# Gating weights carried in the rows and applied at the down product, with the final sum on VectorE

### Which function is being tuned?

```python
x = x + attention_0(layernorm(x), ctx, masks)
h = layernorm(x)                                     # layer 0: 8 experts, hidden size 512
scores, idx = top_k(h @ Wg.T, 2); scores = softmax(scores)
x = x + sum_k scores[:, k] * (silu(h @ W1[idx_k]) @ W2[idx_k])
x = x + attention_1(layernorm(x), ctx)               # rotary embedding, local window
h = layernorm(x)                                     # layer 1: 8 experts, hidden size 176
p = softmax(h @ gate_w.T); idx = top_k(p + gate_b, 2); w = p[idx]
x = x + sum_k w[:, k] * expert(h, idx_k) + shared_expert(h)
# expert(h): silu((h @ w1 + b1) * (h @ w3 + b3)) @ w2 + b2
```

### What was edited?

The rows have room for four words behind their 128 features; the first holds the result's index, and the second now holds the gating weight. In layer 1 VectorE writes the weights there in `choose`. In layer 0 it computes them for each group of batches in `place`, with an exponential on ScalarE (`second_exp`), and the computation over all 32 batches behind the loop is removed. When VectorE copies a routed down product out of PSUM, it multiplies it by the weight of the tile's rows. A load into one of the eight tile buffers, where the buffer last held a routed tile, also waits until that tile's down product has been copied. ScalarE's scalings (`weigh`) are removed in both places. In `combine` the eight loads no longer wait for one another, each chunk has a semaphore of its own, the stores follow all loads, and VectorE makes the additions.

```diff
         def take_results(j):
-            pool.wait_ge(weighted, j + 1)
+            pool.wait_ge(results_in[j % 2], 32 * (j // 2) + 32)
...
-        def weigh(j):
...
+        def second_exp(g):
+            size = GROUPS[g][1]
+            act.wait_ge(shift_ready, g + 1)
+            nc.scalar.activation(gap[:, 1, 0:size], gap[:, 0, 0:size], ACT.Exp).then_inc(prob_ready, 1)
...
-            if rope and k % 2 == 0 and live(k + 8):
-                weigh((k + 8) // 2)
...
+            if not rope and k - 1 in CHOOSE_AT[0]:
+                second_exp(CHOOSE_AT[0].index(k - 1))
...
         if not rope:
-            act.wait_ge(shift_ready, 1)
-            nc.scalar.activation(top[:, 1, :], top[:, 0, :], ACT.Exp).then_inc(prob_ready, 1)
             fill_up(act, range(E // 2))
...
+            if not rope:
+                V.tensor_tensor(gap[:, 0, 0:size], topv[:, b0:b0 + size, 1], topv[:, b0:b0 + size, 0], ALU.subtract).then_inc(shift_ready, 1)
             if rope:
                 do(V.tensor_tensor(posk[:, :, 0:size, :], chosen, prob[:, 0:size, :].unsqueeze(1).broadcast_to([128, 2, size, E]), ALU.mult))
-                do(V.tensor_reduce(st["wsel"][1][:, :, b0:b0 + size], posk[:, :, 0:size, :], AX.X, ALU.add))
+                do(V.tensor_reduce(out_rows[:, at:at + size, :, D + 1].rearrange("p b k -> p k b"), posk[:, :, 0:size, :],
+                                   AX.X, ALU.add))
...
         def place(g, taken):
-            b0, size, _ = GROUPS[g]
+            b0, size, at = GROUPS[g]
+            if not rope:
+                first, second = (out_rows[:, at:at + size, c, D + 1] for c in range(2))
+                dve.wait_ge(prob_ready, g + 1)
+                do(V.tensor_scalar(gap[:, 0, 0:size], gap[:, 1, 0:size], 1.0, None, ALU.add))
+                do(V.reciprocal(first, gap[:, 0, 0:size]))
+                V.tensor_tensor(second, gap[:, 1, 0:size], first, ALU.mult)
...
-        wsel = st["wsel"][layer]
         steps.wait(dve)
-        if not rope:
-            do(V.tensor_tensor(top[:, 0, :], topv[:, :, 1], topv[:, :, 0], ALU.subtract))
-            dve.sem_inc(shift_ready, 1)
-            dve.wait_ge(prob_ready, 1)
-            do(V.tensor_scalar(top[:, 0, :], top[:, 1, :], 1.0, None, ALU.add))
-            do(V.reciprocal(wsel[:, 0, :], top[:, 0, :]))
-            do(V.tensor_tensor(wsel[:, 1, :], top[:, 1, :], wsel[:, 0, :], ALU.mult))
...
     def load(sp, n):
         s, i = n % U, routed(n)
         wait(sp, xsT_ready, n - (U - 1))
         if routed(n - U) is not None:
             wait(sp, xi_copied, noted_before(n - U + 1))
+            wait(sp, ys_ready, n - U + 1)
...
         def load_results(c):
-            wait(sp, results_in, 32 * c)
             for k in range(2):
                 sp.dma_start(yg[:, k, c * U:(c + 1) * U, :], ...
-                             [:, c * U:(c + 1) * U, :]).then_inc(results_in, 16)
+                             [:, c * U:(c + 1) * U, :]).then_inc(results_in[c], 16)
...
         for c in range(CH):
             load_results(c)
-            if c > 1:
-                store(c - 2)
-        store(CH - 2)
-        store(CH - 1)
+        for c in range(CH):
+            store(c)
...
-        def take_results(c, half):
-            pool.wait_ge(weighted, 2 * c + (half + 1))
-            y = [yg[:, k, c * U + half * HU:c * U + (half + 1) * HU, :] for k in range(2)]
-            nc.gpsimd.tensor_tensor(y[0], y[0], y[1], ALU.add).then_inc(summed, 1)
-            pool.wait_ge(summed, 2 * c + (half + 1))
-            pool.wait_ge(ys_ready, slot_of((c + 1) * U - 1) + 1)
-            xb = x[:, c * U + half * HU:c * U + (half + 1) * HU, :]
-            nc.gpsimd.tensor_tensor(xb, xb, y[0], ALU.add).then_inc(x_done, 1)
...
-        def weigh(t):
...
         def y_copy(n):
             if routed(n) is not None:
                 wait(dve, ys_out[n % U], 16 * sent_before(n))
                 dve.wait_ge(yp_ready, n + 1)
-                V.tensor_copy(ys[:, n % U, :], yp).then_inc(ys_ready, 1)
+                dve.wait_ge(xs_in[n % U], 16 * (n // U) + 16)
+                V.tensor_scalar(ys[:, n % U, :], yp, xs[:, n % U, D + 1:D + 2], None, ALU.mult).then_inc(ys_ready, 1)
...
+        if two:
+            for c in range(CH):
+                dve.wait_ge(results_in[c], 32)
+                for half in range(2):
+                    b0 = c * U + half * HU
+                    dve.wait_ge(ys_ready, slot_of(b0 + HU - 1) + 1)
+                    xb = x[:, b0:b0 + HU, :]
+                    steps.then(dve, V.tensor_tensor(xb, xb, yg[:, 0, b0:b0 + HU, :], ALU.add))
+                    V.tensor_tensor(xb, xb, yg[:, 1, b0:b0 + HU, :], ALU.add).then_inc(x_done, 1)
```

More of the change, by code:

```diff
@@ L212, in attention @@
         pad8 = swap[:, 1232:1848].bitcast(U8)
-        top = sb("top", [128, 2, B])
+        gap = sb("gap", [128, 2, 4])
         bias_qk = sb("bias_qk", [128, 2, TK], BF16)
@@ L267, in attention @@
         results_in = [sem(f"results_in{i}") for i in range(2)]
-        weighted = sem("weighted")
         x_taken = sem("x_taken")
@@ L271, in attention @@
     else:
-        vm_set, mv_set, counts_ready = sem("vm_set"), sem("mv_set"), sem("counts_ready")
+        mv_set, counts_ready = sem("mv_set"), sem("counts_ready")
     maps_done = sem("maps_done")
@@ L388, in gpsimd @@
                                         .rearrange("k (a c) o -> k a (c o)", c=3)[:, :, 0:3:2], 1.0)
-            last.then_inc(vm_set, 1)
+            steps.then(pool, last)
             nc.gpsimd.memset(out_rows[:, :, :, :], 0.0).then_inc(mv_set, 1)
             nc.gpsimd.memset(onesb[:, :], 1.0).then_inc(mv_set, 1)
-            pool.wait_ge(vm_set, 1)
             pool.wait_ge(mv_set, 3)
@@ L559, in router_exp @@
             nc.scalar.activation(prob[:, 0:size, :], shift[:, 0:size, :], ACT.Exp).then_inc(prob_ready, 1)
-        if rope:
-            weigh(0)
         act.wait_ge(consts_in, n_const)
@@ L1071, in experts @@
         up_ready, hb_ready, h_ready = sem("up_ready"), sem("hb_ready"), sem("h_ready")
-        results_in = sem("results_in")
-        weighted = sem("weighted")
-        summed = sem("summed")
+        results_in = [sem(f"results_in{c}") for c in range(B // U)]
         x_done = sem("x_done")
@@ L1198, in gpsimd @@
             send(n)
[L1199 to L1202, removed]
     def scalar(act):
@@ L1223, in h_copy @@
             nc.scalar.activation(hT[:, n % 2, :, :], hTp[0][:, 0:FC, :], ACT.Copy).then_inc(hT_copied, 1)
-        def weigh(t):
[L1227 to L1234, removed]
         x_copy(0)
         x_copy(1)
-        weighed = 0
         for n in range(NS + 1):
@@ L1245, in scalar @@
                 silu(n)
[L1246 to L1249, removed]
             yield n
-        if two:
-            for t in range(weighed, B):
-                weigh(t)
     def vector(dve):
@@ L1370, in build @@
         st = {"ctx": ctx, "x": sb("x_res", [128, B, D]), "cst": sb("cst", [128, C_END]), "identb": sb("identb", [128, 128], BF16),
-              "wsel": [sb(f"wsel{l}", [128, 2, B]) for l in range(2)], "Wg": [sb(f"Wg{l}", [128, E]) for l in range(2)],
+              "Wg": [sb(f"Wg{l}", [128, E]) for l in range(2)],
               "dest": sb("dest", [128, B, 2], U32), "fill": sb("fill", [128, E], I32),
```

### What did one profiled run look like?

The page is one execution under the profiler, slowest core; times in us unless marked ns, Lnnn a source line. Parts: engine busy times, 40 slices in busy tenths (PEclk is TensorE's granted clock), DMA queues, the critical chain, the costliest instruction groups (busy, mean ns, idle before and its releaser), DMA issues.

```text
span 914.3 us, 21585 instructions
## 1 busy us (share of the span) xinstructions
PE 757.2 (83%) x7184; PEld 604.0 (66%) x7184; DVE 528.8 (58%) x1634; ACT 469.5 (51%) x1160; POOL 524.1 (57%) x915
## 2 busy tenths in 40 slices
PE   3899999998763999999299999999876799999940
PEld 2677767666543999999167777777654577766730
DVE  3477877876423553333167789888664665555520
ACT  2456565655532444443356766665454455555564
POOL 6234566766461676667455448777645316666645
PEclk9999999999985999999589999999978899999975
DMA  7700000000013222221200111111112132222255
GB/s 206 317 3 2 14 20 25 20 22 29 25 36 85 65 71 75 72 68 49 63 25 27 30 40 49 47 43 44 47 36 68 51 82 81 78 79 77 79 146 142
DMA packets 65760, 58.02 MB, mean 63 GB/s; under 512 B 10611, under 2 KB 58995, under 8 KB 65110
## 3 DMA queue, kind: packets, MB, share of 16 engines
q1 hardware_dynamic: 56822, 38.27, 15.2%
q0 software_dynamic: 8704, 18.11, 5.9%
q10 hardware_dynamic: 128, 0.27, 0.1%
HBM read 34.30 MB, written 24.47 MB: 64 GB/s over the span
## 4 chain that ended last, share of the span: by engine, by line
PE 36%; POOL 22%; issue 16%; DVE 11%; ACT 5%; another core or an unknown queue 3%; DMA 2%; SPq 1%; POOLq 1%; DVEq 0%; ACTq 0%
POOL results L1181 16%; PE ptp L911 9%; PE M L922 5%; PE S L897 5%; PE S L899 4%; POOL xi L1174 3%; DVE pr L746 3%; DVE mx L745 3%; ACT pT L541 2%; PE M L967 2%; PE M L930 2%; DVE stats L634 2%; PE M L970 1%; PE M L974 1%
## 5 line engine op out<-in xcount | busy, mean ns | idle before, releaser
L541 ACT ACTIVATE pT<-ptp 77x512 f32<-77x512 f32 x256 | 145.4, 590 | 146.0 <-PE ptp L911 145.3
L1181 POOL DMA_INDIRECT results<-early,xi x144 | 149.7, 1040 | 92.4 <-DVE early L1275 80.1
L911 PE MATMUL ptp<-cst,pr 128*77 128x128 f32 x1024 | 150.5, 281 | 21.9 <-ACT pT L541 19.5
L466 POOL DMA_INDIRECT rows<-out_rows,posi x128 | 126.2, 986 | 53.8 <-issue 29.9
L911 PEld LDWEIGHTS ptp<-cst,pr 128*77 128x77 f32 x1024 | 119.4, 151 | 37.2 <-ACT pT L541 33.1
L1211 ACT ACTIVATE early<-S 128x128 f32<-128x128 f32 x176 | 48.5, 276 | 163.2 <-PE S L1303 101.3
L405 POOL TENSOR_TENSOR negm<-zero,mv 128x4 f32<-128x4 f32 x40 | 9.0, 226 | 164.4 <-DVE mv L637 159.1
L745 DVE TENSOR_REDUCE mx<-S 128x16 f32<-128x1232 f32 x64 | 90.9, 1420 | 6.2 <-PE S L899 6.2
L746 DVE TENSOR_TENSOR pr<-S,mx 128x1232 f32<-128x1232 f32 x64 | 92.2, 1441 | 2.2
L1310 PE MATMUL S<-W,early 128*128 (+1 forms) x208 | 83.3, 483 | 0.0
L1315 PE MATMUL S<-early,w1s 128*128 128x128 f32 x576 | 77.9, 279 | 0.6 <-ACT early L1211 0.6
(11 more groups left out here) (164 smaller groups left out, 1546.5 us busy)
## 6 DMA issues: line engine op xcount, KB each, us to landing
xs<-rows SPq DMA_DIRECT2D x144, 66.0 KB, 1.8
first_w<-in_e_W SPq DMA_DIRECT2D x2, 2048.0 KB, 10.3
swap<-results SPq DMA_DIRECT2D x32, 128.0 KB, 2.2
first_w<-results SPq DMA_DIRECT2D x8, 512.0 KB, 5.1
results<-early,xi POOLq DMA_INDIRECT x144
rows<-out_rows,posi POOLq DMA_INDIRECT x128
rows<-out_rows SPq DMA_DIRECT2D x32, 64.0 KB
xs<-rows SPq DMA_DIRECT2D x32, 64.0 KB
```

What stands on the lines that cost most here:

```text
L466: nc.gpsimd.indirect_dma_start(rows[:, :], bass.IndirectOffsetOnAxis(posi[:, k, n:n + 1], 0), out_rows[:, ring_slot(n), k, :], None).then_ ...
L541: nc.scalar.activation(pT[:, r, :, :], ptp[r % 2][0:TK, :, :], ACT.Exp, scale=SCALE).then_inc(exp_done, 1)
L911: last = nc.tensor.transpose(ptp[r % 2][0:TK, j, :], pr[:, n % 2, r * J + j, :], ident)
L1181: nc.gpsimd.indirect_dma_start(results[:, :], bass.IndirectOffsetOnAxis(xi[:, s:s + 1], 0), ys[:, s, :], None)\
```

### How long did it take before?

| what | value |
|---|---|
| median of three runs | 916.15 us (911.06 to 917.16) |
| the profiled execution | 916.17 us, span 914.3 us |
| mean granted TensorE clock | 0.932 |
| TensorE (PE) busy | 757.2 us, 83% |
| VectorE (DVE) busy | 528.8 us, 58% |
| ScalarE (ACT) busy | 469.5 us, 51% |
| GpSimd (POOL) busy | 524.1 us, 57% |
| share of the chain that ended last | PE 36%, POOL 22%, issue 16%, DVE 11%, ACT 5% |

### What did the forecast say?

Loads, ScalarE scalings and GpSimd additions were taken to bound the end; elsewhere PE, VectorE and GpSimd's scatters. Terms of -14.5, -3, +1, -1.5, -2 and +2 summed to -18, so 898 us, between 891 and 907.

### Did it help?

The kernel now needs 2.2% less time.

| | before | after |
|---|---|---|
| median of ten runs each | 915.01 us (911.06 to 918.63) | 895.07 us (892.05 to 897.98) |
| the profiled execution, and its span | 916.17 us, 914.3 us | 892.48 us, 890.7 us |
| mean granted TensorE clock | 0.932 | 0.942 |

The ratio is 0.9777, 95% interval 0.9753 to 0.9801: 20 us or 2.2% faster. 898 us had been forecast.

What follows compares the result with a forecast made beforehand.

Steps and rivals of the forecast that it cites:

- the tail: Final sum at the end: without scaling, with all loads queued, transfers bound it and VectorE's additions mostly hide; 14.5 us less.
- an ending that stays: After the last stores land near 896.5 us, 3 us of ending were still reckoned.
- The gates of layer 0: End of layer 0's attention: VectorE's wait for ScalarE partly goes, 3 us less; small steps in `place`, 1 us more.
- The start of layer 1's attention: The 1.28 us scaling between load and addition goes: 1.5 us less.
- The scalings within that attention: The other fifteen scalings in layer 1's attention mostly lie in ScalarE's idle time: 2 us less.
- The slots: 144 routed slots: multiplying copy perhaps 0.06 us longer, loads wait for an earlier tile's copy; 2 us more in all.
- The rival of the forecast: Loads' new wait costs lead, each of 144 routed slots grows 0.15 us, ending at 920 us; slower by over 1%: 0.04.
- the forecast's 3.5: Terms outside the tail: gates 3 us less and 1 more, start 1.5 less, other scalings 2 less, slots 2 more.

Runs made afterwards that it cites:

- Layer 0's part alone: Kernel before with the change's gates, unscaled adding of layer 0's results, and layer 0's multiplying copy and load wait; layer 1's scaling and tail old: 902.41 against 911.61 us.

### Why was the prediction right?

The forecast was 898 us, 18 us less than before; measured were 895.07 us, 20 us less. The main cause is the one it named, the tail: the final sum behind the last slots. With the change made in layer 1 alone the kernel took 894.85 us against 911.61 us, and the stretch from the first final load to the end shrank from 39.9 to 23.1 us; the whole change made it 23.2 us. That the total came within 3 us is in part luck: some 4 us of the tail's gain have a cause that the forecast did not see, and outside the tail the traces show larger gains than the forecast's, of which the whole kernel's time shows only a part.

**The tail, forecast 14.5 us less, measured 16.7 us less.** The forecast was that with no scaling and all loads issued at once the transfers would set the pace and VectorE's additions would hide behind them. They did. Before, three sequences ran at nearly the same pace for each chunk: loads that waited for one another (5.85 us and more), ScalarE's scalings (4.78 us) and GpSimd's additions (5.1 us). Hence freeing the loads alone gives little: with only the loads issued at once the kernel before gained some 2 us (ratio 0.9974; 2.1 us in the stretch), as GpSimd's additions then set the pace. With the scalings gone too and the additions still on GpSimd the stretch took 33.9 us, 3.9 us less again; with the additions on VectorE 23.2 us, the last 10.7 us. In this order the three steps make up the 16.7 us. With the loads alone chained again the changed kernel lost 6.4 us in the stretch. The scalings or the additions alone were not taken out of the kernel before.

The sizes inside the term were off, in opposite directions. The loads were to land 14.6 us after the first issue, at 320 GB/s; the last landed 884.26 - 867.53 = 16.7 us after it. The view of transfers over the tail after the change shows why: the loads moved about 290 GB/s for most of the time; the 350 at the right are the stores behind them.

```profile
GB/s 0 105 0 0 90 161 348 347 297 289 290 290 291 289 292 289 290 291 291 289 290 290 290 291 289 290 292 289 333 349 343 350 346 347 329 294 301 297 24 0
```

Against that, 3 us were reckoned for an ending that stays; it shrank to 0.4 us. The forecast took the 7.5 us between the last addition and the end to be the store and fixed costs. The store took 3.3 us of it; the rest was GpSimd's closing drain, which lasts 7.3 us from the end of GpSimd's last instruction. With the additions on VectorE it ended at 873.5 us, unseen. One GpSimd instruction of 0.19 us, made to wait for the last addition, brought it back: the end came 4.5 us after SyncE had seen the last store land, in place of 0.4 us. By this, about 4 us of the tail's 16.7 are due to GpSimd's early end and not to faster additions. The kernel with that late instruction took 27.3 us for the stretch, 12.6 us less than before: without the unforeseen part the tail would have given less than the forecast 14.5 us.

SyncE's waits over the tail say the same, if the name is read with care. Before:

```profile
SPq L1362 <- PEq L1362: 4.1, 1, 4.1
SPq L1362 <- DMA out_x<-x_res: 2.8, 1, 2.8
```

After:

```profile
SPq L1324 <- DMA out_x<-x_res: 2.8, 1, 2.8
SPq L1324 <- PEq L1324: 0.2, 1, 0.2
```

TensorE's sequencer is named as the one that came last, but TensorE's own drain was over at 880.3 us; the only instruction of the block's end that lasted until 914.1 us was GpSimd's.

**The gates of layer 0, forecast 3 us less at their old place and 1 us more at their new one.** The mechanism was right, the size in the traces too small. Before, the exponential waited on ScalarE behind the copies of layer 1's values, and the padding fills behind it: they began at 281.88 us, after the change at 277.12 us. In three traces with the old gates VectorE waited 3.7, 7.3 and 7.4 us for ScalarE there, and layer 0's first result left at 299.3 to 302.6 us; in the five with the new gates at 293.6 to 296.5 us. The mean granted clock from 230 to 270 us differs between these traces, from 0.84 to 0.92, so those of like clock are compared. At 0.92 the first result left at 299.3 us with the old gates, at 0.90 at 294.7 us with the new ones; at 0.86 and 0.87 at 301.6 and 302.6 us with the old ones, at 0.84 at 296.5 us with the new ones. This makes some 5 us less in place of a net 2 us; the 2.8 us between the traces before (0.92) and after (0.84) are too few. The steps added to `place` cost nothing that shows up to there: the maxima of the 30th batch began at 217.11 us before and at 217.23 us after.

**The start of layer 1's attention, forecast 1.5 us less, measured 4.2 us less.** This term was too small by 2.7 us. It counted one scaling of 1.28 us between a load and an addition. But in ScalarE's program the copy of the turned rows, which TensorE needed, stood behind the scaling of a later pair. Before, that scaling waited for its load until 449.43 us, and the copy began at 450.63 us, though TensorE had turned the rows by 447.7 us. Without the scalings neither that load nor that wait is on the chain. The stretch took 22.7 to 22.9 us in three traces with the scaling and 18.6 to 18.7 us in five without.

**The scalings within that attention, forecast 2 us less, measured 1 us less.** The stretch from the first maxima to the last took 205.0 to 205.8 us with them and 203.4 to 204.9 us without; most of the 20 us of these scalings lay in ScalarE's idle time.

**The slots, forecast 2 us more.** The multiplying copy took 0.35 us in place of 0.29 us, and layer 0's 72 scatters took 135.8 to 136.4 us in place of 135.3 to 135.5, close to 1 us more. In layer 1 any loss is lost in the scatter of that stretch (120.3 to 122.2 us with the plain copy, 120.8 to 124.3 us with the multiplying one). The rival of the forecast was that a tile's load, which now also waits for the copy of the tile eight before, would lose its lead and cost 22 us. It costs nothing that the traces show: TensorE's idle time that ends with a tile's landing, the last number of these rows of the pages before and after, fell from 16.4 to 12.4 us.

```profile
L1303 PE MATMUL S<-cst,xs 128*128 128x128 f32 x176 | 49.8, 283 | 22.1 <-DMA xs<-rows 16.4
```

```profile
L1265 PE MATMUL S<-cst,xs 128*128 128x128 f32 x176 | 50.0, 284 | 15.2 <-DMA xs<-rows 12.4
```

**What stays open.** Layer 1's part alone gave 16.8 us (intervals of its ratio, 0.9776 to 0.9854, so 13 to 20 us) and layer 0's part alone 9.2 us (6 to 13 us), 26 us together, while the whole change gave 20 us (18 to 23 us). The stretches of the traces make 26 us as well: 16.7 us in the tail, some 5 at the gates, 4.2 at the start of layer 1's attention and 1 within it, less 1 in the slots. The 20 us of the whole are sound: the changed kernel with the late GpSimd instruction, with the additions on GpSimd and with chained loads took 894.47, 900.79 and 896.64 us, and less the 4.1, 10.7 and 6.4 us that their tails took longer each comes to 890.1 to 890.3 us, 20.4 us below the 910.63 us of the kernel before. The profiled pair's 23.7 us say nothing else, as those two executions lay 1.2 us above and 2.6 us below their medians. So with 16.7 us in the tail the medians leave some 3 us for the rest, close to the forecast's 3.5, where the traces show some 9. Whether that difference is chance within these intervals or an interaction that the profiled executions do not show, these runs do not tell.

### What carries over to other kernels?

Where loads, scalings and additions of a last stage follow one another at nearly the same pace, reckon the stage with one of them after the other made free: here the loads alone gave 2 us, the scalings as well 6, all three 16.7. Look also at what closes the program: an engine whose closing drain is long should finish early, so the last work goes to another one. And count a wait with everything that stands behind it in the same engine's program: taking out scalings of 1.28 us gave back 4.2 us at a start where the load of one had not landed yet.

### What did the runs show of the hardware?

GpSimd's closing drain took 7.5 to 8.6 us in all eight traces and ended 7.3 us after its last instruction in each of the three where that was followed up, even where the engine had been idle for 21 us before a last instruction of 0.19 us; SyncE's took 7 ns, TensorE's 0.71 us, VectorE's 0.3 to 0.73 us, ScalarE's 0.41 us, and 3.5 us where scalings were still to finish. The Trainium skill (VectorE: DVE Perf Modes, The DRAIN you can't avoid) gives "~12 ns constant" for the DRAINs which the runtime adds ahead of and behind a kernel, on all five engines. Those above are instructions of the program's own block (line 1362 before, 1324 after), so that figure is not one for them, and they were far longer on four of the five.

An addition of 128 x 512 elements took 1.26 us on GpSimd and 0.69 us on VectorE, 1.8 times as long. The Trainium skill (GPSIMD Engine Reference, Elementwise — side-by-side cycle accounting) gives 1.96 times for an addition of 2048 elements, so the trace agrees in kind, with a somewhat smaller ratio.
